# Ten chunks of 78 pairs instead of twelve of 65, slots that rotate through all tiles, and no loop on VectorE

## The diff under test

`CHUNK` becomes 78, so a tile has ten chunks; a store is 4992 KB, one run of 39,936 bytes in each partition, and there are 40 stores instead of 48. Ten is no multiple of three, so the slot is taken by the number of the chunk through all tiles (`c = tile * CHUNKS + k`). All counts that VectorE and SyncE wait for are constants written out for each chunk, and VectorE's loop over tiles 1 to 3 is unrolled. The three slots grow from 97.5 to 117 KB of each partition. The helpers `chunk_range` and `chunk_rows` stay as they are.

```diff
--- before.py
+++ after.py
@@ -17,12 +17,12 @@
 FIRST_LOADS = [(36, 40), (28, 36), (0, 28)]
 
 
+
 SLOTS = 3
-CHUNK = 65
+CHUNK = 78
 CHUNKS = PAIRS // CHUNK
-ROUNDS = CHUNKS // SLOTS
-
-assert CHUNKS * CHUNK == PAIRS and ROUNDS * SLOTS == CHUNKS
+
+assert CHUNKS * CHUNK == PAIRS
 assert GROUPS * GROUP == FEATURES and GROUPS % 2 == 0 and GROUP <= BANK_FEATURES
 
 
@@ -103,12 +103,13 @@
             for tile in range(tiles):
                 for k in range(CHUNKS):
                     low, high = chunk_range(k)
-                    sp.wait_ge(chunk_ready, tile * CHUNKS + k + 1)
+                    c = tile * CHUNKS + k
+                    sp.wait_ge(chunk_ready, c + 1)
                     sp.dma_start(out[tile * P:(tile + 1) * P, low:high, :],
-                                 products[k % SLOTS][:, :, :]).then_inc(stored[k % SLOTS], 16)
+                                 products[c % SLOTS][:, :, :]).then_inc(stored[c % SLOTS], 16)
 
             for slot in range(SLOTS):
-                sp.wait_ge(stored[slot], 16 * tiles * ROUNDS)
+                sp.wait_ge(stored[slot], 16 * len(range(slot, tiles * CHUNKS, SLOTS)))
 
         @block.gpsimd
         def _(pool):
@@ -188,29 +189,22 @@
 
         @block.vector
         def _(dve):
-            def multiply_chunk(tile, k, seen):
-
-                for i, j, count, place in chunk_rows(*chunk_range(k)):
-                    if group_of(i) >= seen:
-                        seen = group_of(i) + 1
-                        dve.wait_ge(proj_ready, tile * GROUPS + seen)
-                    last = dve.tensor_tensor(
-                        products[k % SLOTS][:, place:place + count, :],
-                        feats[:, tile, i:i + 1, :].broadcast_to([P, count, DIM]),
-                        feats[:, tile, j:j + count, :], ALU.mult)
-                last.then_inc(chunk_ready, 1)
-                return seen
-
-            seen = 0
-            for k in range(CHUNKS):
-                if k >= SLOTS:
-                    dve.wait_ge(stored[k % SLOTS], 16 * (k // SLOTS))
-                seen = multiply_chunk(0, k, seen)
-            with dve.Fori(1, tiles) as tile:
+            for tile in range(tiles):
                 seen = 0
                 for k in range(CHUNKS):
-                    dve.wait_ge(stored[k % SLOTS], 16 * ROUNDS * tile + 16 * (k // SLOTS))
-                    seen = multiply_chunk(tile, k, seen)
+                    c = tile * CHUNKS + k
+                    if c >= SLOTS:
+
+                        dve.wait_ge(stored[c % SLOTS], 16 * (c // SLOTS))
+                    for i, j, count, place in chunk_rows(*chunk_range(k)):
+                        if group_of(i) >= seen:
+                            seen = group_of(i) + 1
+                            dve.wait_ge(proj_ready, tile * GROUPS + seen)
+                        last = dve.tensor_tensor(
+                            products[c % SLOTS][:, place:place + count, :],
+                            feats[:, tile, i:i + 1, :].broadcast_to([P, count, DIM]),
+                            feats[:, tile, j:j + count, :], ALU.mult)
+                    last.then_inc(chunk_ready, 1)
 
 
 # ---- launch: one core; inputs and outputs as the reference has them ----
```

## The computation

```python
# r_x: (512, 40, 128) f32, W: (128, 128) f32
I, J = np.triu_indices(40, k=1)               # 780 pairs i < j
proj = jnp.einsum('bnd,ed->bne', x, W)        # every feature vector through W
out = proj[:, I, :] * proj[:, J, :]           # (512, 780, 128) f32
```

## Where the time went without the edit

| | before |
|---|---|
| time, median of 3 runs | 505.68 us (505.66 to 505.83) |
| profiled execution: time, span | 505.62 us, 503.8 us |
| VectorE busy | 433.6 us (86%), 196 instructions |
| TensorE / ScalarE busy | 63.4 us (13%) / 54.2 us (11%) |
| SyncE's and all loads' queue q1 | 7776 packets, 214.96 MB, 99.3% of 16 engines' span |
| HBM read / written | 10.55 MB / 204.47 MB, 427 GB/s over the span |
| stores, issue to landing | 48 of 4160 KB, median 20.5 us |
| first and last store issued | 17.6 us, 482.8 us |

### Its profile

The page is one execution under the profiler, slowest core; times in us unless marked ns, Lnnn a source line. Parts: engine busy times, 40 slices in busy tenths (PEclk is TensorE's granted clock), DMA queues, the critical chain, the costliest instruction groups (busy, mean ns, idle before and its releaser), DMA issues.

```text
span 503.8 us, 1684 instructions
## 1 busy us (share of the span) xinstructions
PE 63.4 (13%) x481; PEld 57.6 (11%) x481; DVE 433.6 (86%) x196; ACT 54.2 (11%) x162; POOL 0.7 (0%) x6
## 2 busy tenths in 40 slices
PE   6659993000000000000000000000000000000000
PEld 5648982000000000000000000000000000000000
DVE  3987899899899989998898999899899989998930
ACT  5638982000000000000000000000000000000000
POOL 0000000000000000000000000000000000000000
PEclk9969997555555555555555555555555555555555
DMA  8999999999999999999999999999999999999997
GB/s 356 424 403 441 427 424 429 447 428 425 434 444 428 428 433 444 428 428 431 447 428 428 431 447 428 428 431 441 433 428 428 436 439 431 428 428 439 433 433 312
DMA packets 7926, 215.11 MB, mean 427 GB/s; under 512 B 880, under 2 KB 1008, under 8 KB 1264
## 3 DMA queue, kind: packets, MB, share of 16 engines
q1 hardware_dynamic: 7776, 214.96, 99.3%
q10 hardware_dynamic: 144, 0.07, 0.0%
HBM read 10.55 MB, written 204.47 MB: 427 GB/s over the span
## 4 chain that ended last, share of the span: by engine, by line
DMA 62%; DVE 25%; issue 5%; DVEq 2%; PE 1%; ACT 0%
DMA out_dram<-products 62%; DVE products L197 25%; DVEq L57 2%; DMA w_in<-in_L_rec_W_dram 1%; PE proj_ps L134 0%; PE turned_ps L125 0%; DVEq L197 0%; DVEq L196 0%; DVEq L209 0%; PE w_ps L143 0%; ACT feats L180 0%; DVEq L212 0%
## 5 line engine op out<-in xcount | busy, mean ns | idle before, releaser
L197 DVE TENSOR_TENSOR products<-feats 128x1280 f32 (+36 forms) x196 | 433.6, 2275 | 49.2 <-DMA out_dram<-products 41.1
L134 PE MATMUL proj_ps<-w_turned,x_turned 128*128 128x128 f32 x320 | 54.7, 295 | 0.6 <-ACT x_turned L174 0.5
L134 PEld LDWEIGHTS proj_ps<-w_turned,x_turned 128*128 128x128 f32 x320 | 43.3, 197 | 5.3 <-ACT x_turned L174 2.1
L125 PE MATMUL turned_ps<-identity,feats 128*128 128x128 f32 x160 | 31.7, 285 | 11.3 <-DMA feats<-in_r_x_dram 10.3
L174 ACT COPY x_turned<-turned_ps 128x256 f32<-128x256 f32 x80 | 30.0, 377 | 12.3 <-PE turned_ps L125 12.1
L180 ACT COPY feats<-proj_ps 128x256 f32<-128x256 f32 x80 | 29.8, 373 | 10.0 <-PE proj_ps L134 4.7
L125 PEld LDWEIGHTS turned_ps<-identity,feats 128*128 128x128 f32 x160 | 20.9, 148 | 12.3 <-issue 10.5
L170 ACT ACT_TABLE_LOAD x1 | 1.3, 1283 | 1.2 <-PEq L224 1.2
L143 PE MATMUL w_ps<-identity,w_in 128*128 128x128 f32 x1 | 0.4, 447 | 4.2 <-DMA w_in<-in_L_rec_W_dram 4.2
L143 PEld LDWEIGHTS w_ps<-identity,w_in 128*128 128x128 f32 x1 | 0.2, 182 | 4.2 <-issue 4.2
L170 ACT COPY w_turned<-w_ps 128x128 f32<-128x128 f32 x1 | 0.3, 266 | 2.3 <-PE w_ps L143 2.3
## 6 DMA issues: line engine op xcount, KB each, us to landing
out_dram<-products SPq DMA_DIRECT2D x48, 4160.0 KB, 20.5
feats<-in_r_x_dram SPq DMA_DIRECT2D x3, 2560.0 KB, 19.5
feats<-in_r_x_dram SPq DMA_DIRECT2D x1, 1792.0 KB, 8.3
feats<-in_r_x_dram SPq DMA_DIRECT2D x1, 512.0 KB, 4.3
feats<-in_r_x_dram SPq DMA_DIRECT2D x1, 256.0 KB, 3.2
w_in<-in_L_rec_W_dram ACTq DMA_DIRECT2D x1, 64.0 KB, 3.3
```

The source lines that it names most:

```text
L125: last = pe.transpose(turned_ps[group % 2][:, n - a, :], feats[:, tile, n, :], identity[:, :])
L134: last = pe.matmul(proj_ps[group % 2][:, k, :], x_turned[group % 2][:, k, :], w_turned[:, :], start=True, stop=True)
L197: last = dve.tensor_tensor(products[k % SLOTS][:, place:place + count, :], feats[:, tile, i:i + 1, :].broadcast_to([P, count, DIM]), feats ...
```

## On the chip

About level: a run takes 0.18% less time than it did.

The changed kernel takes 504.83 us, median of 18 runs (504.55 to 505.25), against 505.69 us (505.55 to 505.90) for the kernel before: 0.86 us less, ratio 0.9982 with a 95% interval of 0.9976 to 0.9989. That is faster by 0.18%, just inside the 0.2% that the prediction called no change.

The account below looks back on a forecast made before the run. The prediction took the DMA engines at 433 GB/s as the bound: stores 472 us before and after, VectorE's work and later first store hidden, some 0.4 us saved on packets and stores, giving 505.3 us, 8 times in 10 between 503.5 and 506.2.

Parts of the forecast that it names:

- no change: Whole kernel's time: within 0.2% of the kernel before, chance 0.63; faster by over 0.2% had 0.27, slower 0.10.
- The DMA sets the end: Stores from 100 to 400 us: DMA engines always busy at 433 GB/s; 40 x 11.81 = 472 us against 48 x 9.84.
- VectorE's work for it: VectorE's multiplication of one larger chunk: about 1.2 x 8.97 = 10.8 us, less than the store's 11.81 us.
- wait 20.49 us for a store: VectorE after its chunk, kernel before: 8.97 us of work, then a wait of 20.49 us for a store to land.
- The later first store: Kernel's start: first store 1.8 us later, near 19.4 us, hidden because loads fill the engines until after 24 us.
- The cost of a packet: DMA engines: 64 fewer packets each and 8 fewer stores gain some 0.4 us; 40 ns per packet would give 503.1 us.
- The pause of VectorE: VectorE near 120 us, kernel before: 3.40 us without work, a pause for its code, hidden behind queued stores.
- strongest way to a slower end: VectorE's straight program: 3.40 us pauses in every other chunk, mean chunk 12.5 us against 11.8, some 27 us more, 533 us.

## Review

### Why the prediction of almost no change was right, and which of its steps were not

**The DMA sets the end.** The prediction said that the DMA engines bound the kernel and that the bytes stay the same, so that fewer, larger stores take as long in all. This held. The engines move 433 GB/s from 100 to 400 us both before and after, a chunk's round became 11.79 us, and VectorE's work for it 10.71 us (10.8 was forecast). The Trainium skill, "DMA: Bandwidth & Descriptors", section "Where 436 GB/s comes from", puts the ceiling of SBUF's 16 DMA ports at 435.2 GB/s. The 433 GB/s measured here lie just below it. One reading went wrong on the way: the prediction has VectorE wait 20.49 us for a store, which is the time from a store's issue to its landing. VectorE multiplies the next two chunks meanwhile and waits about 1 us for each slot.

**The later first store costs nothing.** It was forecast 1.8 us later, behind loads that still fill the engines. It was issued at 19.5 us instead of 17.6. The stretch from 20 to 24 us moved 419 GB/s instead of 450, but over the whole start, from 0 to 44 us, the DMA moved 403 GB/s against 401 before, so nothing was lost.

**The cost of a packet was mis-sized.** The prediction took the loads, in runs of 20 KB and at 425 and 450 GB/s, as proof that a packet costs little, and allowed 0.4 us in all for 64 packets fewer on each engine and eight stores fewer; no row gave that figure, and the gain was 0.86 us, twice as much. Runs with the same bytes in another number of packets gave about 11 ns for each packet on its engine: with each partition's run stored as three packets instead of one, 640 more on each engine, the kernel took 512.25 us instead of 504.83. With chunks of 52 pairs and no loop, 160 more on each engine, the engines' mean end came 1.69 us later than with 78 pairs, 10.6 ns for each packet. For 64 packets that is 0.7 us, and the mean end of the 16 engines moved by 0.68 us between the two traces. Two 4-us stretches that swing by 25 GB/s can't bound a cost of 1%: 11 ns is 0.9% of the 1.23 us that a packet of 33,280 bytes takes. The cost belongs to the packet and not to the store: with the same packets in 120 stores instead of 40 the kernel took 511.30 us, no more than 512.25.

The Trainium skill, "DMA: Bandwidth & Descriptors", section "Why small descriptors are slow (HBM only)", tells of a fixed overhead of about 3 cycles per packet inside the DMA engine; at the 850 MHz that the page gives for the fabric this would be 3.5 ns, an estimate. The runs here show a fixed cost for each packet about three times as large, at runs of 13 to 40 KB; whether it is that overhead they do not show.

**The pause of VectorE was a misreading.** The prediction named 3.40 us without work near 120 us, took it for time in which VectorE waits for its program, and built its strongest way to a slower end on it, 533 us if a straight program paused so in every other chunk. No such pause exists, before or after, and the forecast took no harm only because it counted such pauses as hidden. The chain of waits called the piece "issue", but VectorE's timeline has an instruction of 3328 elements for each partition running right there, 8.89 us busy from 119.70 us with the next. The kernel with 65 pairs and no loop has the same piece, 3.50 us. VectorE's waits between 110 and 360 us, in the kernel before, the one with 65 pairs and no loop, and the changed one (total, times, longest):

```profile
DVE products L197 <- DMA out_dram<-products: 20.9, 24, 1.3
```

```profile
DVE products L203 <- DMA out_dram<-products: 21.1, 26, 1.0
```

```profile
DVE products L203 <- DMA out_dram<-products: 20.6, 21, 1.1
```

All waiting there is for slots, about a microsecond at a time; the straight program brought no pause of its own.

**The loop's part stays open.** With the loop alone taken away, at 65 pairs, the kernel took 505.24 us beside 505.82 for the kernel before, and in a second comparison 505.31 beside 505.74. The prediction gave this part nothing. The runs of the two kernels hardly overlap, but both intervals of the ratio reach no difference (0.9982 to 1.0, and 0.9983 to 1.0001), so a gain of 0.4 to 0.6 us is likely and not shown. If it is real, it isn't in the engines' mean work (499.34 us before; 499.53 and 499.31 without the loop) but in how far the last of the 16 engines falls behind the others (1.82 us; 1.05 and 1.53). The changed kernel has no loop either, and its last engine is 1.82 and 1.67 us behind the mean, so the two gains do not simply add up in its traces. Why the last engine is late was not settled.

**The main cause.** The change left the kernel bound by the same bytes at the same rate, 433 GB/s, so 505.69 us could move little. Of the 0.86 us that it gained, the part of the packets is shown: 384 to 320 store packets on each DMA engine at about 11 ns, 0.7 us of each engine's work. In time, with the loop out on both sides, 65 to 78 pairs gave 0.41 us (505.31 to 504.90), too little to be clear of the intervals by itself. The rest of the 0.86 us would be the loop's, which is not shown.

### What to carry to other kernels

Where transfers run end to end for the whole span, as here, expect from larger transfers about the fixed cost of a packet times the packets saved on one engine; measure that cost by splitting the runs of one transfer, with the bytes left alone. Before a piece of the chain that is called "issue" is taken for a pause, look at the engine's timeline: it may lie inside a running instruction. A rise or fall of one or two tenths of a per cent can also be the one DMA engine that ends last, so look at the mean end of all of them as well.

### What was not expected of the hardware

The cost of a packet was nearly the same for runs of 13,312, 26,624, 33,280 and 39,936 bytes: 10.6 to 11.9 ns by the engines' mean ends. The regular spacing of packets would have given less. Estimated from the start times in the traces, with each packet taken to follow the oldest one still running, the most common spacing on an engine is 1473 ns for 39,936 bytes and 494 ns for 13,312, so (3 x 494 - 1473) / 2 = 4.5 ns for each packet more. The mean spacings, 1474.4 and 499.4 ns, give 11.9 ns: the rest is in scattered delays of a few ns. Three times as many stores of the same packets took no longer, 511.30 against 512.25 us. And the last of the 16 DMA engines ended 0.9 to 1.8 us behind their mean, which is as much as the whole effect of this change or more.
